# Two decoder blocks on eight cores: context loads in halves and earlier, the up bias summed outside TensorE, one relay for the down factor, a shorter fp4 rounding, and new orders on every engine

## The chip, the cores and the metric

The kernel runs on one Trainium2 chip, on 8 cores. Each core computes 2 of the 16 sequences; the cores exchange nothing. The metric is the device time of the slowest core in microseconds. A core has five engines with queues of their own: TensorE (PE; PEld is its weight load), VectorE (DVE), ScalarE (ACT), GpSimd (POOL) and SyncE (SP), which here only issues transfers. Each engine works through its list strictly in the order in which the program gives it, and waits for semaphores in that order too.

## The reference

`x` is (16, 112, 256), the context (16, 375, 256), all in float32. Six sublayers follow each other, each `x = x + f(layernorm(x))`:

```
a  causal attention, one head of 64, wq wk wv wo with biases
x  16 heads of 16: attention over x itself (112 keys) and over the context (375 keys),
   two softmaxes, mixed by sigmoid(g) per head, then Wo
f  h = x W_exp + b_exp;  h = butterfly(h, up);  h = gelu(h + up_bias)
   h = butterfly(h, down);  h W_con + b_con + down_bias          (hidden size 1024)
r  causal attention, 16 heads of 16, rotary positions
c  16 heads over the context, queries and keys rms-normed, no output product
m  fp4_linear(silu(fp4_linear(x, w_gate)) * fp4_linear(x, w_up), w_down)   (704 wide)
```

`butterfly` has 10 stages; stage k mixes the pairs of features whose index differs in bit k by 2x2 matrices. `fp4_linear` quantises both operands in blocks of 16 along the contracted axis: the scale is the block's largest magnitude / 6, and `x/scale` is rounded to the nearest of 0, 0.5, 1, 1.5, 2, 3, 4, 6.

## The kernel before, in words

**Loads.** SP issues all weights as packs of 128 rows, one transfer a pack, in the order first, attn, ctx, xaux, xown, up, down, fbias, cross, rope, fp4 (line 1719). `ctx` holds both sequences' contexts, `xaux` the context's key and value weights of sublayer x.

**Butterflies.** They are never applied to the tokens. They are folded into the weights next to them. Bits 0 to 6 lie inside a tile of 128 features, bits 7 to 9 across the 8 tiles. For `up`, POOL multiplies the low stages' coefficients into 128x128 blocks (`f_low`, line 1605) and the high ones into others (`high_blocks`, 1647); TensorE multiplies the low blocks with `W_exp` (`fold_up`, 474); ScalarE copies the result to `f_g0` (`fold_up_in`); SP moves it by eight transfers within the on-chip memory into an order in which the high bits lie inside a tile (`move_up`, line 1725, "the relay"); TensorE multiplies with the high blocks (`unfold_up`, 483), and ScalarE copies to `f_up`, which shares the memory of `f_g0`. A ninth tiny product does the same for the bias column (`unfold_bias`, 492: 8 products with one column). `down` goes the other way: `unfold_down` (500), a relay (`move_down`, 1733), `fold_down` (508), and a second relay back (1735), before `f_contract` (530) uses it.

**Quantisation.** Rounding x/scale to the fp4 grid adds and subtracts a power of two taken from the number's own exponent. DVE computes the scales, masks the exponent out of the bits (line 1440 for the weights, 1413 for the tokens) and multiplies (1442, 1414); POOL scales, adds, subtracts and multiplies back for the weights, in 6 chunks of 704 columns (1661 to 1668), and the same add, subtract, multiply for three of the four hidden halves (lines 269 to 271); DVE does the rest.

**Attention.** For x, TensorE computes scores (389), DVE their maxima (1319), TensorE turned scores with the maximum as a bias (410, 413), ScalarE the exponentials to one of 6 slots of `PT` (961), TensorE the weighted sums (437).

**The order.** Everything around the change is an order written out by hand: one list of calls for each engine at the end of `tensor`, `scalar`, `vector`, `gpsimd` and `sync`. Each call of TensorE's list names the PSUM bank (0 to 7) that it writes, and `take` makes it wait until the bank's last user has been read. Work of sublayers f, c and m that needs no token fills TensorE's list while a, x and r are computed.

## Time and profile before

| | us |
|---|---|
| runs of the kernel: median of 3 (lowest to highest) | 214.66 (214.16 to 215.03) |
| the profiled execution | 216.16 |
| its span, slowest core (others 208.6 to 212.6) | 214.4 |
| TensorE busy | 193.9 |
| DVE / ScalarE / POOL busy | 113.4 / 89.3 / 66.9 |
| TensorE idle before the first `unfold_up` | 5.6 |
| mean granted TensorE clock of that core | 0.921 |

A page of the profile shows one execution on the slowest core, from its first to its last instruction (the span); the execution's own time is a little longer. Busy times of engines overlap. Idle time is put down to what ended it. The granted clock is a share of 2.4 GHz; 0.50 is 1.2 GHz.

### The profile page before, as it was taken

How to read it: one execution, taken by the hardware profiler on the slowest of the kernel's cores; microseconds unless marked ns; L12 is line 12 of the kernel's file. 1: busy time of each engine (PE TensorE's matmuls, PEld its weight loads, DVE VectorE, ACT ScalarE, POOL GpSimd, SP SyncE). 2: the span in 40 equal slices, each digit the busy share in tenths (PEclk: the TensorE clock that was granted, in tenths of full speed). 3: DMA queues.
4: the chain of work that ended last, by engine and by line, in shares of the span. 5: the costliest groups of instructions: out<-in, count | busy, mean ns of one | idle time of the engine just before them, and what ended most of it. 6: DMA issues, size and time to landing. Idle time of an engine off the chain costs nothing.

```text
span 214.4 us, 3857 instructions; the slowest of 8 cores (208.6 to 214.4 us)
## 1 busy us (share of the span) xinstructions
PE 193.9 (90%) x1454; PEld 123.2 (57%) x1454; DVE 113.4 (53%) x239; ACT 89.3 (42%) x181; POOL 66.9 (31%) x63
## 2 busy tenths in 40 slices
PE   7869999999639999999999999999979998986874
PEld 2546664677137665576688778647555555543442
DVE  2422236979403977338455633767514147799900
ACT  3412221436503426573575755443355865511110
POOL 3200499172920642964857000000000000037400
PEclk9975888999966999999999999999999999999558
DMA  7999999502991029100000000000000000000000
GB/s 141 272 348 326 333 325 358 216 0 50 120 195 32 3 59 125 15 0 5 3 0 0 3 0 0 5 0 0 5 0 3 0 0 3 0 3 0 0 21 21
DMA packets 5713, 16.03 MB, mean 75 GB/s; under 512 B 640, under 2 KB 4288, under 8 KB 5056
## 3 DMA queue, kind: packets, MB, share of 16 engines
q1 hardware_dynamic: 5552, 15.52, 28.5%
q8 instruction: 12, 0.20, 0.4%
q10 hardware_dynamic: 144, 0.27, 0.4%
q14 instruction: 5, 0.04, 0.1%
HBM read 12.41 MB, written 0.23 MB: 59 GB/s over the span
## 4 chain that ended last, share of the span: by engine, by line
PE 73%; DVE 11%; DMA 5%; issue 4%; ACT 3%; POOL 1%; SPq 1%; ACTq 0%; DVEq 0%
PE PS L315 7%; PE PS L413 6%; PE PS L306 5%; PE PS L437 5%; DMA pk_xaux<-xaux 5%; PE PS L681 4%; PE PS L389 4%; PE PS L616 4%; PE PS L519 3%; PE PS L530 3%; DVE negmax L1319 2%; PE PS L500 2%; PE PS L569 2%; PE PS L465 2%; PE PS L483 2%
## 5 line engine op out<-in xcount | busy, mean ns | idle before, releaser
L961 ACT ACTIVATE PT<-PS 125x896 f32<-125x896 f32 (+1 forms) x32 | 28.8, 916 | 19.8 <-PE PS L437 7.0
L1319 DVE TENSOR_REDUCE negmax<-PS 112x4 f32<-112x448 f32 (+1 forms) x16 | 18.0, 1165 | 18.6 <-PE PS L389 18.5
L269 POOL TENSOR_TENSOR K<-K,V 112x352 f32<-112x352 f32 x3 | 2.7, 889 | 68.5 <-DVE V L1414 68.5
L1664 POOL TENSOR_TENSOR pk_xown<-pk_xown 128x704 f32<-128x704 f32 x6 | 10.0, 1673 | 26.6 <-DVE pk_xown L1442 26.6
L437 PE MATMUL PS<-PT,V 125*32 125x112 f32 (+1 forms) x512 | 16.1, 263 | 0.4 <-ACT PT L961 0.4
L437 PEld LDWEIGHTS PS<-PT,V 125*32 125x32 f32 (+1 forms) x512 | 11.6, 109 | 7.0 <-issue 4.9
L413 PE MATMUL PS<-Q,K 64*125 64x448 f32 (+1 forms) x64 | 14.6, 536 | 0.0
L681 PE MATMUL PS<-pk_down,d_lowA 128*112 128x256 f32 (+1 forms) x24 | 10.6, 595 | 3.0 <-ACT d_lowA L1080 1.7
L315 PE MATMUL PS<-pk_xaux,pk_ctx 128*125 128x256 f32 x24 | 10.2, 579 | 1.6 <-DMA pk_xaux<-xaux 1.6
L656 PE MATMUL PS<-pk_up,xnT 128*112 128x352 f32 x32 | 9.9, 463 | 1.4 <-ACT xnT L912 1.4
L1248 DVE TENSOR_TENSOR X<-PS,X 112x256 f32<-112x256 f32 x8 | 3.4, 423 | 14.5 <-PE PS L681 7.9
L483 PE MATMUL PS<-d_w,pk_up 128*128 128x128 f32 x32 | 5.8, 355 | 5.6 <-issue 5.6
L912 ACT ACTIVATE f_g<-PS 128x514 f32<-128x514 f32 (+1 forms) x8 | 4.8, 599 | 14.6 <-PE PS L483 10.3
L616 PE MATMUL PS<-Q,K 64*125 64x448 f32 x48 | 10.4, 557 | 0.0
L1666 POOL TENSOR_TENSOR pk_xown<-pk_xown 128x704 f32<-128x704 f32 x6 | 10.0, 1672 | 0.5
L389 PE MATMUL PS<-K,Q 32*112 32x487 f32 x64 | 9.7, 682 | 0.5 <-DVE negmax L1319 0.5
L1661 POOL TENSOR_TENSOR pk_xown<-pk_fp,m_sc 128x704 f32<-128x704 f32 x6 | 8.3, 1385 | 5.0 <-DVE m_sc L1433 4.3
L681 PEld LDWEIGHTS PS<-pk_down,d_lowA 128*112 128x112 f32 (+1 forms) x24 | 5.8, 267 | 6.8 <-issue 3.8
L483 PEld LDWEIGHTS PS<-d_w,pk_up 128*128 128x128 f32 x32 | 5.4, 261 | 7.5 <-issue 7.5
L912 ACT ACTIVATE pk_down<-PS 128x512 f32<-128x512 f32 x10 | 5.8, 598 | 8.3 <-PE PS L508 4.3
L1240 DVE TENSOR_SCALAR xn<-X,meanvar,rstd 112x256 f32<-112x256 f32 x12 | 5.6, 469 | 6.2 <-ACT rstd L908 6.1
L315 PEld LDWEIGHTS PS<-pk_xaux,pk_ctx 128*125 128x125 f32 x24 | 6.3, 285 | 4.3 <-issue 3.3
(207 smaller groups left out, 402.3 us busy)
## 6 DMA issues: line engine op xcount, KB each, us to landing
pk_up<-up SPq DMA_DIRECT2D x1, 2164.0 KB, 19.3
pk_down<-down SPq DMA_DIRECT2D x1, 2144.0 KB, 25.3
pk_fp<-fp SPq DMA_DIRECT2D x1, 2112.0 KB, 34.6
pk_down<-pk_down SPq DMA_DIRECT2D x16, 128.0 KB, 4.4
pk_xown<-xown SPq DMA_DIRECT2D x1, 1282.0 KB, 12.9
pk_up<-f_g SPq DMA_DIRECT2D x8, 128.5 KB, 5.6
pk_rope<-rope SPq DMA_DIRECT2D x1, 1024.0 KB, 29.0
pk_cross<-cross SPq DMA_DIRECT2D x1, 768.0 KB, 27.0
```

The source lines that it names most:

```text
L306: last = pe.matmul(PS[:, bank, 0:TC], w[:, k, m * 128:(m + 1) * 128], ctxT[:, b, k, :], start=k == 0, stop=k == KD - 1)
L315: last = pe.matmul(PS[0:KT, bank, 0:D], ctxT[:, b, k, t * KT:(t + 1) * KT], w[:, k, :], start=k == 0, stop=k == KD - 1)
L389: last = pe.matmul(PS[0:T, bank + i, 0:T + TC], Q[pair(i), b, m, 2 * (i % 2) + e, :], K[pair(i), b, m, :], start=True, stop=True)
L413: last = pe.matmul(PS[0:n, bank + i, 0:R * T], K[strip(i), b, m, at], Q[strip(i), b, m].rearrange("p r t -> p (r t)"), start=False, stop=True)
L437: last = pe.matmul(PS[32 * r:32 * r + 32, bank, (m * NS + i) * T:(m * NS + i + 1) * T], V[0:n, b, t, head(m, i, r), :], PT[0:n, slot, i, r ...
L483: last = pe.matmul(PS[:, bank, i * 128:(i + 1) * 128], f_wexp[:, t, k * 128:(k + 1) * 128], f_block[:, t * 128:(t + 1) * 128], start=True, ...
L616: last = pe.matmul(PS[0:KT, bank + i, 0:R * T], K[strip(i), b, m, keys(t)[0]], Q[strip(i), b, m].rearrange("p r t -> p (r t)"), start=True ...
L681: last = pe.matmul(PS[0:T, bank, 0:D], hqT[b][0:n, t, :], m_wdT[0:n, t, :], start=t == 0, stop=t == NTD - 1)
L912: act.activation(dst, src, ACT.Copy).then_inc(*bk.read(name))
L961: act.activation(PT[0:n, slot], PS[0:n, bk.at(name):bk.at(name) + NS, 0:R * T], ACT.Exp).then_inc(*bk.read(name))
L1319: last = v.tensor_reduce(negmax[:, b, :, at:at + 3:2], PS[0:T, bank:bank + 4, lo:hi], AX.X, ALU.max, negate=True)
L1664: gp.tensor_tensor(xr, xr, magic, ALU.add).then_inc(s("m_rounded"), 1)
```

## The change

- **Loads.** `ctx` goes in two halves, one a sequence, and `xaux` in two, keys and values; the order is first, keys, context 0, values, context 1, attn, xown, up, and on as before. Each product waits for its own half.
- **Up bias.** `unfold_bias` on TensorE is dropped. A table `f_path` (3 x 64 columns a row, 98 KB more in `up`) holds the high stages' coefficients by path; POOL multiplies them and the bias column (`bias_paths`), DVE sums 8 of each (`unfold_bias`). Since `f_up` overwrites that column, its copies wait for `f_paths`.
- **Down factor.** The high blocks' result is moved once; `fold_down` writes straight to `d_wcon`, and the relay back is gone.
- **Rounding.** ScalarE takes the magnitude times ROUND (`m_magnitudes`, `m_token_magnitudes`, `m_hidden_magnitudes`); DVE needs one operation instead of two for the weights (`m_powers`), and for tokens and hidden halves none, as the larger-than and the add or subtract are one operation (`rounded`). POOL rounds no hidden half any more; DVE does all four.
- **Orders.** All five lists are new. In TensorE's, the context products and `fold_up(0)` come earlier, all `unfold_down` but the first and all `fold_down` later, and the second hidden halves first. In POOL's, `f_low` comes ahead of `high_blocks`.

```diff
-    "xaux": (("x_wka", KD * D), ("x_wva", KD * D), ("x_bka", KD), ("x_bva", D), ("x_g", H)),
+    "xaux": (("x_wka", KD * D), ("x_bka", KD), ("x_wva", KD * D), ("x_bva", D), ("x_g", H)),
...
             def f_contract(b, half, bank):
-                pe.wait_ge(s("d_back"), 16 * NHT)
+                for j in range(2 * half, 2 * half + 2):
+                    pe.wait_ge(*bk.done(f"f_down{j}"))
...
             def unfold_up_out(k, half):
                 name = f"f_up{k}{half}"
-                copy(name, f_up[:, k, half * 512:(half + 1) * 512], PS[:, bk.at(name), :])
+                act.wait_ge(s("f_paths"), 3)
+                dst = f_up[:, k].rearrange("p (t i u) -> p u t i", t=NHT, u=8)[:, 4 * half:4 * half + 4]
+                copy(name, dst, PS[:, bk.at(name), :].rearrange("p (u t i) -> p u t i", u=4, t=NHT))
...
+            def m_magnitudes(c):
+                act.wait_ge(s("m_xr"), c + 1)
+                act.activation(m_magic, m_xr, ACT.Abs, scale=ROUND).then_inc(s("m_abs"), 1)
...
             def unfold_bias():
-                v.wait_ge(*bk.filled("f_hb"))
-                v.tensor_tensor(f_hb[:], PS[:, bk.at("f_hb"), 0:NHT], col["f_upb"], ALU.add).then_inc(*bk.read("f_hb"))
+                v.wait_ge(s("f_paths"), 3)
+                v.tensor_reduce(f_hb[:], f_path[:, 1], AX.X, ALU.add).then_inc(s("f_sums"), 1)
+                v.wait_ge(s("f_sums"), 1)
+                v.tensor_tensor(f_hb[:], f_hb[:], col["f_upb"], ALU.add).then_inc(s("f_hb"), 1)
...
+            def rounded(sem, done, dst, sc, xr, magic):
+                v.wait_ge(s(sem + "_abs"), 1)
+                v.scalar_tensor_tensor(out=xr, in0=magic, scalar=ROUND, in1=xr, op0=ALU.max, op1=ALU.add).then_inc(s(sem), 1)
+                v.wait_ge(s(sem), done + 1)
+                v.scalar_tensor_tensor(out=xr, in0=magic, scalar=ROUND, in1=xr, op0=ALU.max, op1=ALU.subtract).then_inc(s(sem), 1)
+                v.wait_ge(s(sem), done + 2)
+                v.scalar_tensor_tensor(out=dst, in0=xr, scalar=-1.0, in1=bcast(sc, 2, BLK), op0=ALU.mult, op1=ALU.mult).then_inc(s(sem), 1)
...
             def m_powers(c):
-                v.wait_ge(s("m_xr"), c + 1)
-                v.tensor_scalar(m_magic.bitcast(I32), m_xr.bitcast(I32), EXPONENT, None, ALU.bitwise_and).then_inc(s("m_powers"), 1)
-                v.wait_ge(s("m_powers"), 2 * c + 1)
-                v.tensor_scalar(m_magic, m_magic, 1.0, ROUND, ALU.max, ALU.mult).then_inc(s("m_powers"), 1)
+                v.wait_ge(s("m_abs"), c + 1)
+                v.tensor_scalar(m_magic, m_magic, ROUND, None, ALU.max).then_inc(s("m_powers"), 1)
...
+            def bias_paths(part):
+                sem = s("f_paths")
+                if part == 0:
+                    gp.wait_ge(s("ld_up"), 16)
+                    gp.tensor_tensor(f_path[:, 0], f_path[:, 0], f_path[:, 1], ALU.mult).then_inc(sem, 1)
+                    gp.wait_ge(sem, 1)
+                    gp.tensor_tensor(f_path[:, 0], f_path[:, 0], f_path[:, 2], ALU.mult).then_inc(sem, 1)
+                else:
+                    for j in range(4):
+                        gp.wait_ge(*bk.done(f"f_g{j}"))
+                    gp.wait_ge(sem, 2)
+                    gp.tensor_tensor(f_path[:, 1], f_path[:, 0], bcast(f_g0[:, :, D], 1, NHT), ALU.mult).then_inc(sem, 1)
...
+            whole("first")
+            load("xaux", "xkeys", 0, xkeys)
+            load("ctx", "ctx0", 0, KD * TC)
+            load("xaux", "xvalues", xkeys, pack["xaux"].shape[1])
+            load("ctx", "ctx1", KD * TC, NB * KD * TC)
+            for name in ("attn", "xown", "up", "down", "fbias", "cross", "rope", "fp4"):
+                whole(name)
```

The new lists around the two relays and in the tail (calls that the prediction speaks of; other calls stand between the lines marked so):

```
TensorE   spin  turn_tokens(a,0)  a_values(0)  a_project(0)  context_keys(x,0,1)  a_scores(0)
          context_values(x,0,1)  context_values(x,0,0)  a_turn(0)  context_values(x,1,1)  a_weighted(0) ...
          x_scores(0,0,0)  fold_up(3)  fold_up(1)  fold_up(2)  x_scores(0,0,1)  turn_tokens(x,1)  fold_up(0)
          x_project(1,q)  x_values(0)  x_scores(0,1,1)  x_project(1,k)  x_values(1)  turn_maxima(x,0)
          x_scores(1,1,1)  unfold_down(0)  x_turned_scores(0,0,2)  (0,0,3)  (0,0,1)  x_scores(1,1,0)
          unfold_up(0,1)  unfold_up(1,1)  x_turned_scores(0,1,0)  (0,0,0)  x_scores(1,0,0)
          x_turned_scores(0,1,3)  weighted x3  unfold_down(2)  x_turned_scores(0,1,1)  unfold_up(1,0)
          unfold_down(1)  unfold_down(3)  unfold_up(0,0)  x_scores(1,0,1)  x_turned_scores(0,1,2)
          weighted x4  turn_maxima(x,1)  weighted  context_keys(c,0,1)  fold_down(0) ...
          m_turn(0)  m_product(0,1)  m_product(0,0)  m_turn(1)  m_product(1,0)  m_product(1,1)
          m_turn_hidden(0,1)  m_turn_hidden(0,0)  m_down(0,0)  m_down(0,1)
          m_turn_hidden(1,0)  m_turn_hidden(1,1)  m_down(1,0)  m_down(1,1)
DVE       ... quotients(c,1)  norm(5,1)  m_tokens(1)  m_hidden(0,1)  m_tokens_rounded(1)  m_hidden(0,0)
          m_rounded(0,1)  m_hidden(1,0)  m_rounded(0,0)  m_hidden(1,1)  m_rounded(1,0)  m_rounded(1,1)
```

## Rows read from the trace of the kernel before

**Rows 1.** The page's head and its section on busy time (us, share, instructions).
```profile
span 214.4 us, 3857 instructions; the slowest of 8 cores (208.6 to 214.4 us)
PE 193.9 (90%) x1454; PEld 123.2 (57%) x1454; DVE 113.4 (53%) x239; ACT 89.3 (42%) x181; POOL 66.9 (31%) x63
```

**Rows 2.** The waits of TensorE: in total, times, longest, in us.
```profile
PE PS L483 <- issue: 5.6, 1, 5.6
```

**Rows 3.** Stretches: length, busy us and instructions by engine, granted clock, DMA share, GB/s.
```profile
13.00:23.00 10.00, 10.00 (x25) 6.55 (x26) 2.91 (x9) 1.22 (x7) 0.00 (x0) 0.50 1.02 338
29.00:37.00 8.00, 8.00 (x33) 3.27 (x31) 4.29 (x7) 1.41 (x3) 7.61 (x10) 0.82 1.05 357
...
57.00:62.50 5.50, 0.00 (x0) 0.00 (x0) 1.15 (x1) 0.92 (x1) 2.82 (x3) 0.84 1.13 147
62.50:67.70 5.20, 5.16 (x24) 3.96 (x24) 0.00 (x0) 1.19 (x2) 0.00 (x0) 0.51 0.51 121
...
90.00:140.00 50.00, 50.00 (x449) 36.43 (x446) 27.52 (x57) 27.81 (x61) 19.37 (x14) 1.00 0.01 2
...
194.00:197.30 3.30, 1.47 (x6) 0.83 (x6) 3.09 (x8) 0.36 (x1) 2.68 (x3) 1.00 0.00 0
197.30:211.00 13.70, 11.19 (x29) 6.62 (x29) 6.16 (x13) 1.54 (x5) 2.52 (x4) 0.50 0.03 8
```

**Rows 4.** The timeline around the relays (start, length, engine, line, out<-in).
```profile
50.23 0.61 ACT L912 ACTIVATE f_g<-PS 128x514 f32<-128x514 f32 x1
50.87 6.37 SPq L1725 DMA_DIRECT2D pk_up<-f_g  x8
57.40 5.95 SPq L1733 DMA_DIRECT2D pk_down<-pk_down  x8
62.54 3.75 PE L483 MATMUL PS<-d_w,pk_up 128*128 128x128 f32 x16 [5.63 <-issue]
77.44 5.14 SPq L1735 DMA_DIRECT2D pk_down<-pk_down  x8
```

**Rows 5.** Transfers: chain of waits; timeline of issues; the page's issues, us to landing.
```profile
3.09 9.70 DMA pk_xaux<-xaux
...
7.77 0.74 SPq L1719 DMA_DIRECT2D pk_fp<-fp  x1
...
pk_up<-up SPq DMA_DIRECT2D x1, 2164.0 KB, 19.3
pk_fp<-fp SPq DMA_DIRECT2D x1, 2112.0 KB, 34.6
pk_down<-pk_down SPq DMA_DIRECT2D x16, 128.0 KB, 4.4
```

**Rows 6.** The timeline: POOL's low blocks of the up factor.
```profile
27.78 5.42 POOL L1605 TENSOR_TENSOR f_lowA<-f_lowA,pk_up 128x64 f32<-128x64 f32 x5
```

**Rows 7.** TensorE's groups by line and shape: busy us, mean ns, idle before.
```profile
L413 PE MATMUL PS<-Q,K 64*125 64x448 f32 (+1 forms) x64 | 14.6, 536 | 0.0
L500 PE MATMUL PS<-pk_down,d_w 128*128 128x256 f32 x16 | 4.4, 396 | 0.0
L492 PE MATMUL PS<-pk_up,d_w 128*128 128x1 f32 x16 | 1.9, 252 | 0.0
```

**Rows 8.** Groups by line: the weights' rounding on POOL, ScalarE's exponentials.
```profile
L961 ACT ACTIVATE PT<-PS 125x896 f32<-125x896 f32 (+1 forms) x32 | 28.8, 916 | 19.8 <-PE PS L437 7.0
L1664 POOL TENSOR_TENSOR pk_xown<-pk_xown 128x704 f32<-128x704 f32 x6 | 10.0, 1673 | 26.6 <-DVE pk_xown L1442 26.6
```

**Rows 9.** The tail: groups of DVE and POOL, then the timeline of the last operations.
```profile
L1412 DVE SCALAR_TENSOR_TENSOR K<-pk_down,t_sc 112x352 f32<-112x352 f32 x2 | 1.7, 842 | 0.1
L269 POOL TENSOR_TENSOR K<-K,V 112x352 f32<-112x352 f32 x3 | 2.7, 889 | 68.5 <-DVE V L1414 68.5
...
202.92 0.52 DVE L271 TENSOR_TENSOR V<-K,t_sc 112x352 f32<-112x352 f32 x1
211.67 0.42 DVE L1248 TENSOR_TENSOR X<-PS,X 112x256 f32<-112x256 f32 x1 [7.87 <-PE PS L681]
```

More of the change, by code:

```diff
@@ L485, in unfold_up @@
                 last.then_inc(*bk.full(f"f_up{k}{half}"))
-            def unfold_bias(bank):
-                pe.wait_ge(s("f_block"), 3)
-                pe.wait_ge(s("f_moved"), 16 * NHT)
-                take("f_hb", bank)
-                for t in range(NHT):
-                    last = pe.matmul(PS[:, bank, t:t + 1], f_block[:, t * 128:(t + 1) * 128], f_wexp[:, t, D:D + 1], start=True, stop=True)
-                last.then_inc(*bk.full("f_hb"))
             def unfold_down(j, bank):
@@ L737, in tensor @@
+            weighted("x", 0, 0, 1, 2)
+            weighted("x", 0, 0, 2, 0)
+            unfold_down(2, 0)
+            x_turned_scores(0, 1, 1, 2)
             unfold_up(1, 0, 0)
+            unfold_down(1, 1)
+            unfold_down(3, 0)
             unfold_up(0, 0, 1)
-            x_scores(1, 1, 0, 2)
-            unfold_up(1, 1, 0)
-            unfold_up(0, 1, 1)
-            fold_down(1, 0)
-            fold_down(3, 1)
-            fold_down(0, 0)
-            x_scores(1, 0, 0, 2)
-            unfold_bias(1)
@@ new lines, in tensor @@
+            x_turned_scores(1, 0, 3, 0)
+            fold_down(2, 3)
+            fold_down(3, 4)
+            x_turned_scores(1, 0, 1, 0)
+            x_turned_scores(1, 1, 0, 4)
+            x_turned_scores(1, 0, 2, 6)
+            x_turned_scores(1, 0, 0, 0)
+            turn_gate_up(1, 0, 3)
+            x_turned_scores(1, 1, 3, 6)
+            open_sums("x", 1, 0, 0)
+            open_sums("x", 1, 1, 1)
+            weighted("x", 1, 0, 0, 5)
+            turn_values("x", 0, 3)
+            x_turned_scores(1, 1, 1, 4)
@@ new lines, in tensor @@
+            fold_down(1, 6)
+            output("x", 0, x_wo, 3)
+            weighted("x", 1, 0, 1, 2)
+            weighted("x", 1, 0, 2, 4)
+            weighted("x", 1, 0, 3, 1)
+            weighted("x", 1, 1, 0, 3)
+            weighted("x", 1, 1, 1, 2)
+            weighted("x", 1, 1, 2, 0)
+            weighted("x", 1, 1, 3, 5)
+            context_values("c", c_wv, 1, 0, 0)
+            turn_sums("x", 1, 4)
+            turn_gate_up(1, 2, 1)
+            turn_tokens("f", 2, 0, 3)
+            context_values("c", c_wv, 1, 1, 0)
@@ L1578, in vector @@
             m_tokens(0)
+            m_tokens_rounded(0)
             quotients("c", 1)
@@ L1582, in vector @@
             m_tokens(1)
+            m_hidden(0, 1)
+            m_tokens_rounded(1)
             m_hidden(0, 0)
-            m_hidden(0, 1)
+            m_rounded(0, 1)
             m_hidden(1, 0)
+            m_rounded(0, 0)
             m_hidden(1, 1)
+            m_rounded(1, 0)
             m_rounded(1, 1)
@@ L1717, in sync, with load, whole @@
                 sp.dma_start(X[:, b, :], a["x"][b]).then_inc(s("ld_x%d" % b), 16)
-            for name in ("first", "attn", "ctx", "xaux", "xown", "up", "down", "fbias", "cross", "rope", "fp4"):
-                sp.dma_start(pack[name][:], a[name]).then_inc(s("ld_" + name), 16)
+            def load(name, part, lo, hi):
+                sp.dma_start(pack[name][:, lo:hi], a[name][:, lo:hi]).then_inc(s("ld_" + part), 16)
+            def whole(name):
+                load(name, name, 0, pack[name].shape[1])
+            xkeys = KD * D + KD
+            whole("first")
[5 more added lines that the diff above has]
+                whole(name)
             def move_up():
@@ L1806, in low_indices, with high_indices @@
         yield k, pair, row, column
-def high_indices(up):
+def high_indices(which):
     row, u, other = np.arange(128)[:, None, None], np.arange(NHT)[None, :, None], np.arange(NHT)[None, None, :]
-    new, old = (other, row // 16) if up else (row // 16, other)
-    p = row % 16 * NHT + u
+    new, old = {"f_high": (other, row // 16), "d_high": (row // 16, other), "f_path": (u, other)}[which]
+    p = row if which == "f_path" else row % 16 * NHT + u
     for j in range(HIGH):
```

675 lines of the change are left out of this document (332 added, 343 removed).

## The prediction

> **What bounds the kernel now.** The page's first lines come first: TensorE is busy 193.9 of 214.4 us, DVE 113.4, so the gain must come from TensorE: from its work, its idle time or its clock [rows 1]. The waits of TensorE say where it is idle: 5.6 us ahead of one matmul of line 483 (`unfold_up`) are the longest by far [rows 2]. The stretches say what its clock was [rows 3]: 0.50 (the 1.2 GHz level) in 13 to 23 us, right after it had idled for the load; a mean of 0.82 in 29 to 37; idle in 57 to 62.5 and 0.51 until 67.7; full (the 2.4 GHz level) from there to 194, over 50 us of gapless work among it; in 194 to 197.3 it was busy for 1.47 of 3.3 us, and then had 0.50 until 211. A microsecond at 0.50 loses half of what it would have done: about 5 us lost at the front, 2.6 after the relay, 5 in the tail.
>
> The timeline around the long wait gives its cause [rows 4]. ScalarE copies the last folded tiles at 50.23, SP issues the eight relay transfers from 50.87, and TensorE's first `unfold_up` matmul starts at 62.54: 11.7 us for a relay. I use this matmul as the anchor: what happens ahead of it, and how much TensorE work lies behind it.
>
> **Ahead of the anchor.** `fold_up(0)` stood late in TensorE's order (it ends at 50); now it stands right behind the third block of x scores. I walk TensorE's new list with the durations of its own rows. Loads first: `xaux`, with 2.37 MB up to its end, landed at 3.09 + 9.70 = 12.8 [rows 5]. The new order has the same bytes up to the end of `attn`, now behind them: 12.8 for `attn`, and at the 338 GB/s of 13 to 23 us [rows 3] back from there about 12.0 for the second context half, 10.8 for the values' weights, 9.6 for the first half and 8.5 for the keys' weights. TensorE then has context products from about 9.6 instead of 12.9, and its worst idle is about 1 us at 12.7, where `a_turn(0)` needs a bank that DVE empties only behind `a_values(0)`, which waits for `attn`. Whether the clock still falls there I leave open: up to 5 us of TensorE time. `f_low` on POOL starts with `up` at 4.32 + 19.3 = 23.6 and now runs ahead of `high_blocks`: after a first short operation five of 5.42 us in all [rows 6], ready at 29.4. All four `fold_up` are through by about 36 at full clock, by 41 at the worst.
>
> But the relay is issued on the SP queue behind all loads, and `fp4`, the last, lands at 7.77 + 34.6 = 42.4; `xaux`, `up` and `fp4` land in their order of issue, at 12.8, 23.6 and 42.4 [rows 5]. The 98 KB of `f_path` add 0.3. I therefore let the relay's data start at 42.7, wherever between 36 and 42 it is issued, and give it 9.6 us, as the back relay took (issue 77.44 to 82.58, median landing 4.4 us: about 87 [rows 4, 5]); the ends are 7.1 (1.05 MB at the 147 GB/s of 57 to 62.5 us [rows 3]) and 11.7. The anchor goes from 62.54 to 52.3: **-10.2 us** (-8 to -15).
>
> The Trainium skill has a rule here that speaks against issuing early ("DMA: Bandwidth & Descriptors", section "Queues, rings and completion order"): each DMA engine takes the descriptors of a ring in order. By that rule 52.3 stands; if the relay could overtake `fp4`, it would be 36 + 11.7 = 47.7 and the sum 4.6 us lower. No row of before has a relay behind a load.
>
> TensorE reaches the anchor at 46.5 at full clock, later by what 0.82 or 0.50 takes ahead of it: a wait of 0 to 6 us is left, and it hides whatever the front loses. I expect 2 to 5 us, with even odds that the clock falls again as in [rows 3]; half of the 2.6 us lost before comes back: **-1.0**.
>
> **TensorE work behind the anchor.** Ahead of it before, behind it now: three `unfold_down` (line 500: 4.4 us for 4 calls, [rows 7]) and two turned scores (line 413: 14.6 us for 16 calls, with their bias 0.95 each); the other way one block of x scores of 1.0. Together +3.9. `unfold_bias`, 1.95 us of one-column matmuls [rows 7], goes: **+1.9** net. The 0.45 us wait for a bank near it goes too: **-0.4**. Its replacement is three POOL operations of about 0.3 us each and a DVE reduction of 64 elements, at some 41 to 45 us; ScalarE's first `unfold_up` copy needs them only at 53. They hide; without that cover they cost 1.5.
>
> **The second relay.** `unfold_down(1..3)` now run some 10 us behind the anchor, and ScalarE copies the last at about 65 (behind `m_magnitudes(1)`, which waits for POOL). SP issued the same relay from 57.40 before, and its last piece was issued at 63.35 and landed some 3 us later, 8.5 us in all [rows 4]: now 73.5. TensorE comes to `fold_down(0)` at 70.9, counted as above. That is a wait that did not exist: **+2.5** (0 to 5), and for the clock behind it **+1.0** (0 to 2.6). The third relay, `d_back`, is gone: it held nobody, since `f_contract` came 27 us later, and is worth nothing.
>
> **The quantisation of the fp4 weights.** Per chunk DVE gives up one of two operations of 0.53 us, and ScalarE takes one of 704 columns, below the 0.92 of its 896 columns [rows 8]: 0.76. POOL's 1.39, 1.67, 1.67 and 1.40 stay (line 1664 in [rows 8]), so a cycle is at least 1.39 + 0.76 + 0.53 + 4.74 = 7.4 us. It is off TensorE's path: by my walk `turn_gate_up` asks for the fourth chunk at 93 and POOL has it at 92. But `m_magnitudes` stands in ScalarE's line with exponentials queued behind it, `m_powers` in DVE's with `x_maxima(1,0,0)`: where POOL is late, TensorE waits now. For that and other small waits of an order with less idle time: **+1.4** (0 to 4).
>
> **The tail.** Before, DVE's chain ran from 184.5 to 203.44 and TensorE needed 8.2 us more at half clock [rows 3, 9]. POOL had three of the four roundings (0.89 us an operation), and DVE's own were slower beside it: 0.84 us for 352 columns of line 1412, where the last rounding operation, with POOL idle, took 0.52 [rows 9]. Now DVE does all: per half 2.2 us up to the scaled values and 1.7 for three rounding operations, and 2.8 for batch 1's tokens: 4 x 3.9 + 2.8 = 18.4, so it ends at 202.9, no sooner. ScalarE's share (0.4 us a half) lies beside the next half's DVE work; for tokens 0 it stands in the chain and replaces two operations with their gaps, 0.66. What changes is TensorE: both halves of batch 0 are down by then, and after the last rounding a turn, a copy and 3 us of matmuls at full clock are left, ending at 206.5, or 209.5 at half clock, against 211.67. Against it: `m_tokens_rounded(1)` now stands behind `m_hidden(0,1)`, so batch 1 is turned at 189.5, not 187.97, and TensorE idles 2.4 us there. I take 208.3: **-3.3** (-5 to +1).
>
> **Sum.** -10.2 - 1.0 + 1.9 - 0.4 + 2.5 + 1.0 + 1.4 - 3.3 = -8.1. The profiled execution took 216.16 us, 1.8 more than its span: 208.1 now. The median of the runs is 214.66, 1.5 below that execution: **206.5**, of its own 204 to 209.5.
>
> **Rivals.**
> A, no wait is left (chance 0.17): the relay is quicker (7.1 us) or TensorE arrives with it, the second relay is met by a TensorE that runs later, the clock holds. Then 2.5 + 1.0 + 1.6 less: 201.5 to 203. For it: every front delay is absorbed. Against it: two 1 MB relays on one queue.
> B, the waits move instead of going (0.20): the relay takes 11.7 us behind `fp4` (+2.1), the clock falls at both relays (+1.6 +1.6), and the tail gives nothing because the clock falls there as before (+3.3): less some slack, 211 to 214. For it: the clock fell after each idle stretch in [rows 3].
> C, the other side (0.09): POOL's quantisation becomes the bound through ScalarE's line. POOL waited 26.6 us for DVE's powers before [rows 8]; now it waits for a place in two lines. At 9.9 us a cycle, 2.5 over the 7.4 I count, five cycles hold TensorE for 12.5 us: 219. It decides from 9.3 us on; below that the kernel is still faster. Against it: ScalarE was busy only 28 of the 50 us of the middle [rows 3].
> D, the change doesn't bring TensorE forward at all (0.04): `attn`, loaded later, holds DVE's line, and the whole first block runs as late as before; 214.
>
> 0.5%, about what can be told from no change here, is 1.1 us: faster below 213.6, slower above 215.7. The forecast (0.50), A and nearly all of B are faster: 0.85; the rest of B with D is 0.06; C is 0.09. The range leaves out C and the last of B: 201.8 to 212.5.
>
> **What would show it.** First `unfold_up` matmul near 52 with a wait of 2 to 5 us ahead of it, and SP's first relay issue by 42 (step wrong if the data don't start behind `fp4`); a wait ahead of the first `fold_down` (line 508) of 2 to 3 us; no clock of 0.50 in 13 to 23; gaps between POOL's chunks under 3 us; DVE gapless from batch 1's tokens to the last rounding, and the last matmul within 6.5 us of it. The forecast is wrong if the anchor lies beyond 56, or if exponentials wait behind `m_magnitudes`.

## The result, and the profile after

The changed kernel takes 205.03 us (median of 4 runs, 204.84 to 206.33), the kernel before 214.41 on the same chip (4 runs, 212.91 to 215.03): a ratio of 0.956, with a 95% interval of 0.951 to 0.962. Ratios and their intervals leave out executions in which the cores of one die ran longer at a lower granted clock; medians take all runs of a kernel. The prediction was 206.5 us with a range of 201.8 to 212.5. The profiled execution took 204.93 us with a span of 203.1 on its slowest core, against 214.4 before [rows 1].

From its page: the head, the busy times, and the granted clock in 40 slices of the span:

```profile
span 203.1 us, 3815 instructions; the slowest of 8 cores (197.4 to 203.1 us)
PE 180.3 (89%) x1438; PEld 115.7 (57%) x1438; DVE 107.8 (53%) x231; ACT 98.1 (48%) x193; POOL 60.5 (30%) x57
...
PEclk9999999999699999999999999999999999999878
```

The span is 11.3 us shorter and TensorE's busy time 13.6: more of it is at full clock, and 1.95 us of one-column matmuls are gone. The waits of TensorE (what it waited for: us in total, times, longest us), to be read against [rows 2]:

```profile
PE PS L472 <- issue: 3.1, 1, 3.1
PE PS L489 <- DMA pk_down<-pk_down: 2.6, 1, 2.6
...
PE PS L626 <- DVE xn L1434: 1.9, 1, 1.9
...
PE PS L399 <- ACT f_g L893: 0.6, 2, 0.3
```

L472 is the first `unfold_up` matmul, the anchor of the prediction (line 483 before): its wait fell from 5.6 to 3.1. L489 is `fold_down(0)`, which had no such wait before. L626 is a wait of the tail, and L399 comes up again below. The stretches, against [rows 3]:

```profile
core 1: us, PE busy (x) PEld busy (x) DVE busy (x) ACT busy (x) POOL busy (x), PEclk, DMA share, GB/s
13.00:23.00 10.00, 8.10 (x40) 5.04 (x40) 3.80 (x12) 2.74 (x9) 2.13 (x3) 1.00 0.99 338
29.00:37.00 8.00, 8.00 (x44) 4.86 (x44) 5.79 (x10) 3.26 (x8) 6.08 (x11) 1.00 1.03 359
52.00:55.50 3.50, 3.50 (x16) 3.40 (x16) 2.16 (x3) 1.11 (x1) 0.00 (x0) 0.52 0.00 0
74.40:77.10 2.70, 0.07 (x2) 0.04 (x1) 1.73 (x5) 0.00 (x0) 0.00 (x0) 1.00 0.30 61
192.00:195.00 3.00, 3.00 (x8) 2.16 (x8) 2.86 (x7) 0.50 (x1) 0.00 (x0) 0.50 0.00 0
```

Both lower clocks of the front (0.50 in 13 to 23, 0.82 in 29 to 37) are gone. Two stretches at 0.50 are left: 3.5 us behind the first relay, 3 us in the tail (before: 5.2 and 13.7). The timeline around the two relays (start, us, engine, line, operation, idle time before it), against [rows 4]:

```profile
37.59 5.12 SPq L1784 DMA_DIRECT2D pk_up<-f_g  x8
...
51.97 3.62 PE L472 MATMUL PS<-d_w,pk_up 128*128 128x128 f32 x16 [3.10 <-issue]
...
54.12 1.11 ACT L893 ACTIVATE f_g<-PS 128x512 f32<-128x512 f32 x1 [5.23 <-PE PS L472]
...
67.24 0.60 ACT L893 ACTIVATE pk_down<-PS 128x512 f32<-128x512 f32 x1 [0.24 <-PE PS L481]
...
67.92 5.67 SPq L1791 DMA_DIRECT2D pk_down<-pk_down  x8
...
77.06 1.13 PE L489 MATMUL PS<-pk_down,d_lowA 128*128 128x256 f32 x4 [2.62 <-DMA pk_down<-pk_down]
```

The anchor moved from 62.54 to 51.97. The relay takes 14.4 us from issue to use, 2.7 more than before. The copy of the unfolded factor takes 1.11 us where that of the down factor takes 0.60. The transfers (KB each, median us from issue to landing), against [rows 5]:

```profile
pk_fp<-fp SPq DMA_DIRECT2D x1, 2112.0 KB, 39.0
...
pk_up<-f_g SPq DMA_DIRECT2D x8, 128.0 KB, 7.5
```

`fp4` was issued at 9.01 and landed at 48.0, not at 42.4: while the relay ran. The tail, with TensorE's matmuls and DVE's last rounding operation, against [rows 3, 9]:

```profile
191.78 4.68 PE L663 MATMUL PS<-pk_down,d_lowA 128*112 128x256 f32 x12 [0.91 <-ACT d_lowA L1072]
...
194.68 0.52 DVE L1434 SCALAR_TENSOR_TENSOR V<-K,t_sc 112x352 f32<-112x352 f32 x1
...
196.39 0.80 PE L650 MATMUL PS<-pk_base,V 112*128 112x112 f32 x6
...
197.42 3.00 PE L663 MATMUL PS<-pk_down,d_lowA 128*112 128x256 f32 x12 [0.24 <-ACT d_lowA L1072]
```

The 12 matmuls of `m_down` take 4.68 us for batch 0, where part of them ran at half clock, and 3.00 for batch 1 at full. The turns at 196.39 had their data since 195.20; TensorE was still in the slowed `m_down` of batch 0.

By stages, with two borders, the anchor and the first turn of the fp4 tokens (181.62 before, 174.67 now). The slowest core is core 2 before and core 1 now; the last column has the mean of the eight cores in the same two executions:

| stage | predicted | slowest core | mean of eight |
|---|---|---|---|
| up to the anchor | -10.2 | -10.6 | -12.2 |
| anchor to the first turn of the tokens | +5.4 | +3.6 | +1.8 |
| from there to the end of the span | -3.3 | -4.3 | -1.7 |
| sum | -8.1 | -11.3 | -12.1 |

The last stage shows why the two differ. Before, it took 32.8 us on core 2 and 29.1 to 29.9 on the seven others; the 13.7 us at half clock stand in core 2's tail alone, the others had 3.4.

The medians of the runs differ by 9.4 us and the two spans by 11.3. The profiled execution of before, at 216.16 us, lay 1.5 us above the median of its first three runs (214.66), which the prediction had taken off, and 1.75 above the median of four (214.41); the one of now lies at its median. So the forecast of 208.1 for the profiled execution is 3.2 us too high, and the one for the median 1.5.

### The profile page after: what moved, and what is told of

Read it like the earlier page. It is cut to its first block, busy times and chain, and to the rows that moved or that the text cites. A ratio compares the mean times of both kernels' runs of the same rounds, so it can differ in the third digit from the quotient of the medians.

```text
span 203.1 us, 3815 instructions; the slowest of 8 cores (197.4 to 203.1 us)
## 1 busy us (share of the span) xinstructions
PE 180.3 (89%) x1438; PEld 115.7 (57%) x1438; DVE 107.8 (53%) x231; ACT 98.1 (48%) x193; POOL 60.5 (30%) x57
## 4 chain that ended last, share of the span: by engine, by line
PE 75%; DMA 7%; DVE 5%; issue 5%; SPq 4%; ACT 3%; ACTq 0%; DVEq 0%
PE PS L402 5%; PE PS L426 5%; DMA pk_attn<-attn 5%; PE PS L598 5%; PE PS L304 5%; PE PS L295 4%; PE PS L663 4%; PE PS L512 4%; PE PS L378 4%; PE PS L500 4%; PE PS L638 2%; PE PS L472 2%; SPq L1791 2%; DMA pk_down<-pk_down 2%; PE PS L489 2%
## 5 line engine op out<-in xcount | busy, mean ns | idle before, releaser
L942 ACT ACTIVATE PT<-PS 125x896 f32<-125x896 f32 (+1 forms) x32 | 29.1, 915 | 14.8 <-PE PS L402 4.8
L1704 POOL TENSOR_TENSOR pk_xown<-pk_xown 128x704 f32<-128x704 f32 x6 | 10.1, 1679 | 23.1 <-DVE pk_xown L1456 23.1
L426 PEld LDWEIGHTS PS<-PT,V 125*32 125x32 f32 (+1 forms) x512 | 11.9, 109 | 6.2 <-issue 5.3
L426 PE MATMUL PS<-PT,V 125*32 125x112 f32 (+1 forms) x512 | 15.0, 261 | 0.0
L893 ACT ACTIVATE f_g<-PS 128x514 f32<-128x514 f32 (+1 forms) x8 | 6.8, 850 | 7.9 <-PE PS L472 6.1
L1706 POOL TENSOR_TENSOR pk_xown<-pk_xown 128x704 f32<-128x704 f32 x6 | 10.2, 1708 | 0.5
L1445 DVE TENSOR_REDUCE m_sc<-pk_fp 128x44 f32<-128x704 f32 x6 | 5.3, 881 | 9.0 <-POOL pk_fp L1708 7.5
L663 PE MATMUL PS<-pk_down,d_lowA 128*112 128x256 f32 (+1 forms) x24 | 7.7, 475 | 1.1 <-ACT d_lowA L1072 1.1
L378 PE MATMUL PS<-K,Q 32*112 32x487 f32 x64 | 8.7, 612 | 0.0
L472 PE MATMUL PS<-d_w,pk_up 128*128 128x128 f32 x32 | 5.8, 350 | 3.1 <-issue 3.1
L1708 POOL TENSOR_TENSOR pk_fp<-pk_xown,m_sc 128x704 f32<-128x704 f32 x6 | 8.3, 1386 | 0.5
L638 PEld LDWEIGHTS PS<-pk_up,xnT 128*112 128x112 f32 x32 | 5.5, 177 | 5.0 <-ACT xnT L893 1.7
L472 PEld LDWEIGHTS PS<-d_w,pk_up 128*128 128x128 f32 x32 | 5.5, 260 | 4.6 <-issue 4.5
L887 ACT ACTIVATE logvar<-meanvar,eps 112x1 f32<-112x1 f32 x12 | 3.5, 293 | 9.2 <-DVE meanvar L1241 9.2
## 6 DMA issues: line engine op xcount, KB each, us to landing
pk_xown<-xown SPq DMA_DIRECT2D x1, 1282.0 KB, 13.1
```

Source lines behind the costliest of these rows:

```text
L378: last = pe.matmul(PS[0:T, bank + i, 0:T + TC], Q[pair(i), b, m, 2 * (i % 2) + e, :], K[pair(i), b, m, :], start=True, stop=True)
L426: last = pe.matmul(PS[32 * r:32 * r + 32, bank, (m * NS + i) * T:(m * NS + i + 1) * T], V[0:n, b, t, head(m, i, r), :], PT[0:n, slot, i, r ...
L472: last = pe.matmul(PS[:, bank, i * 128:(i + 1) * 128], f_wexp[:, t, k * 128:(k + 1) * 128], f_block[:, t * 128:(t + 1) * 128], start=True, ...
L638: last = pe.matmul(PS[0:T, bank + gu, 0:FH], xnT[:, k, tokens(b)], m_wgu[:, k, gu * FF + h * FH:gu * FF + (h + 1) * FH], start=k == 0, sto ...
L663: last = pe.matmul(PS[0:T, bank, 0:D], hqT[b][0:n, t, :], m_wdT[0:n, t, :], start=t == 0, stop=t == NTD - 1)
L893: act.activation(dst, src, ACT.Copy).then_inc(*bk.read(name))
```

## Experiments

All are timed against the kernel before on the same chip; "the changed kernel" was run again beside the second group.

**The early `fold_up(0)` alone.** The kernel before, with the fourth fold and its copy right behind the third:

```diff
             fold_up(3, 6)
             unfold_down(1, 0)
+            fold_up(0, 6)
...
             unfold_down(0, 4)
-            fold_up(0, 6)
```

> The kernel before with one call moved: fold_up(0) and its copy stand right behind fold_up(3). Theory (the start of the first relay carries most of the gain): the last folded tile is copied by about 43 us instead of 50.8, the relay has landed by 55, TensorE reaches unfold_up at 57 without its 5.6 us wait and keeps its clock, which gives back 2.6 more: about 206.5 us, ratio 0.962. Rival (the gain is spread over all parts, or the relay lands no sooner because SP's queue is still busy with the loads): at most 3 us, ratio 0.985 or more.

Measured: 210.15 us, ratio 0.986 (0.980 to 0.991), 3 us less. On the profiled core, core 6, the first relay was issued at 39.84, 11.0 us sooner than in [rows 4]. The longest wait of its TensorE:

```profile
PE PS L410 <- DVE bias L1332: 4.4, 1, 4.4
```

The timeline:

```profile
39.84 5.25 SPq L1725 DMA_DIRECT2D pk_up<-f_g  x8
...
47.84 0.89 DVE L1429 TENSOR_REDUCE m_sc<-pk_fp 128x44 f32<-128x704 f32 x1 [4.16 <-DMA pk_fp<-fp]
...
50.22 1.36 DVE L1332 TENSOR_TENSOR bias<-shift,pk_base 128x448 bf16<-128x448 f32 x1
...
51.63 0.40 PE L410 MATMUL PS<-bias,select 64*125 64x448 bf16 x2 [4.43 <-DVE bias L1332]
...
59.33 2.05 PE L483 MATMUL PS<-d_w,pk_up 128*128 128x128 f32 x16
```

The wait for the relay is gone, and another of 4.4 us stands ahead of turned scores, for their bias. DVE has it late because it stood 4.2 us for `fp4`, which landed at 47.8 here, with the relay issued beside it. The other seven cores issued the relay at 41.1 to 44.5, had `fp4` at 42.2 to 43.8, and show no such wait: there TensorE has no idle time ahead of `unfold_up` and starts it at 55.2 to 58.5, where all eight cores of before started at 59.5 to 63.5. There its relay had landed 2.8 us before (54.3 against 57.2 on core 0). What is left to the changed kernel's 50.0 (mean of its eight cores) has to come out of the work ahead of `unfold_up`, not out of the relay.

That so little of it reaches the time has a second cause, in the tail. The cores end at 201.8 to 204.7 us, but cores 1 and 6 at 208.0 and 208.9. These two have half clock for 13.7 us from 191 or 192 us on, the others for 3.4 us or, on core 7, not before the last microsecond. Core 1, then core 0:

```profile
192.00:200.00 8.00, 6.53 (x16) 3.81 (x16) 5.07 (x11) 0.95 (x3) 2.05 (x3) 0.50 0.05 14
...
192.00:200.00 8.00, 6.14 (x22) 3.42 (x20) 3.87 (x9) 0.95 (x3) 0.88 (x2) 0.83 0.05 14
```

So an early relay alone is worth 3 us of the slowest core's time, and more on most cores: the median core of an execution is some 6 us shorter than before. How the rest of the anchor's move divides between the order of the work, the loads and the clock at the front, this run doesn't show.

**The loads as before.** The changed kernel, with `ctx` and `xaux` loaded whole and behind `attn`:

```diff
-            load("xaux", "xkeys", 0, xkeys)
-            load("ctx", "ctx0", 0, KD * TC)
-            load("xaux", "xvalues", xkeys, pack["xaux"].shape[1])
-            load("ctx", "ctx1", KD * TC, NB * KD * TC)
-            for name in ("attn", "xown", ...
+            for name in ("attn", "ctx", "xaux", "xown", ...
```

> The changed kernel with the loads of before (attn, then the whole ctx, then the whole xaux), all lists as changed. Theory (whatever the front loses is absorbed by the wait for the first relay, whose data end with the load stream): TensorE idles and runs at half clock until about 23 us, the wait of 3.1 us before unfold_up is gone, the anchor stays within 2 us of 52: +0 to +1.5 us, about 206. Rival (the early halves are worth what they bring at the front): +4 to +5 us, 209.5.

Measured: 206.05 us, ratio 0.970 (0.965 to 0.974), against 0.956 for the changed kernel in another group. Its longest wait of TensorE:

```profile
PE PS L295 <- DMA pk_xaux<-xaux: 4.5, 1, 4.5
```

TensorE loses 4.5 us at the load, and the relay is issued at 41.64 instead of 37.59, 4 us later. But `unfold_up` starts at 52.94, 1.0 later, with no wait ahead of it: on the slowest cores 3 of the 4 us came out of a wait that was there anyway. Over the eight cores less is absorbed: the relay is issued 4.3 us later (mean 41.1 for 36.9) and `unfold_up` starts 2.7 later (52.7 for 50.0). The loads in halves are worth 1 us by the medians, 2.9 by the ratios; with the two measured in different groups, no closer figure can be given.

**The one-column matmuls back.** The changed kernel, with the eight products of `unfold_bias` computed once more ahead of a block of x scores, their result unused:

```diff
+                if extra:
+                    for t in range(NHT):
+                        pe.matmul(PS[:, bank, t:t + 1], f_block[:, t * 128:(t + 1) * 128], f_wexp[:, t, D:D + 1], start=True, stop=True)
```

> The changed kernel with the eight one-column products of the bias put back on TensorE (their result unused), ahead of x_scores(1,0,1). Theory: a wait of 2.6 us for the second relay stands behind them, so their 1.95 us are absorbed there: 0 to +0.5 us. Rival (as my prediction counted them, in full): +1.9 us, 207. If the one-column products also let the clock fall, as the granted clock on other cores of the kernel before suggests, more.

Measured: 203.94 us, ratio 0.959 (0.952 to 0.966), the changed kernel's within its interval. TensorE's wait at the second relay shrank from 2.6 to 1.3 us:

```profile
PE PS L492 <- DMA pk_down<-pk_down: 1.3, 1, 1.3
```

Over the eight cores the mean wait is 1.1 us, for 2.2 in the changed kernel. The matmuls went into that wait. Taking 1.95 us of TensorE's work away ahead of a relay that TensorE then waits for brought nothing by itself.

**The big load behind the relay.** The changed kernel, `fp4` issued behind the first relay:

```diff
-            for name in (..., "cross", "rope", "fp4"):
+            for name in (..., "cross", "rope"):
...
             move_up()
+            whole("fp4")
             move_down()
```

> The changed kernel with the fp4 load issued by SP behind the eight transfers of the first relay instead of ahead of them. Theory A (relay and load share the engines): the relay, issued at 37.6, lands by 48 instead of 52, unfold_up starts without its 3.1 us wait and without the loss of clock (1.7), but fp4 lands near 53 instead of 48, and m_magnitudes(0) then holds ScalarE for some 3 us: -1 to -2 us, about 203.5. Rival B (the relay would have gone ahead of fp4 anyway): anchor unchanged at 52, fp4 later: +1 to +4 us.

Measured: 211.72 us, ratio 0.992 (0.987 to 0.998): 6.7 us slower than the changed kernel by the medians, 7.7 by the ratios of the two groups. Neither expectation had what holds it. The longest wait of TensorE:

```profile
PE PS L378 <- DVE negmax L1326: 6.5, 1, 6.5
```

And the timeline of SP, TensorE and DVE:

```profile
37.53 5.22 SPq L1784 DMA_DIRECT2D pk_up<-f_g  x8
...
49.61 2.02 PE L472 MATMUL PS<-d_w,pk_up 128*128 128x128 f32 x16 [0.79 <-issue]
...
54.35 0.89 DVE L1445 TENSOR_REDUCE m_sc<-pk_fp 128x44 f32<-128x704 f32 x1 [7.81 <-DMA pk_fp<-fp]
...
58.24 2.24 DVE L1326 TENSOR_REDUCE negmax<-PS 112x4 f32<-112x448 f32 x2
```

The relay did land sooner: 12.1 us from issue (37.53) to use (49.61) instead of 14.4, and over the eight cores 11.9 (11.8 to 12.1) instead of 13.1 (11.9 to 14.4). But DVE stands at `m_scales(0)` for 7.8 us until `fp4` lands at 54.3, with the x maxima of TensorE's path queued behind it in its line. The load was needed early not for what it computes but because of its place in DVE's line.

**The load round the relay.** What DVE needs first stays ahead: two of the six chunks ahead of the relay, four behind it.

```diff
+            load("fp4", "fp4a", 0, 2 * FF)
...
             move_up()
+            load("fp4", "fp4b", 2 * FF, pack["fp4"].shape[1])
             move_down()
```

> The changed kernel with the fp4 load in two parts: chunks 0 and 1 of 6 as before, ahead of the first relay in the queue, chunks 2 to 5 issued behind it. Theory A (the relay shares the transfer engines with the load and not more): the relay then has only what is left of the smaller load beside it and lands at some 46 to 48 instead of 51 us; TensorE arrives at 48.9, so its wait of 3.1 us and the half clock behind it (1.7 us) go: 2 to 4.5 us less. DVE's m_scales(0) has its chunk by 42 and holds nobody, unlike with the whole load behind the relay. Rival B: the relay's landing is set by its own issue and packets, whatever is beside it: no change (within 0.5). Rival C: chunk 2 lands so late, some 60 us, that DVE's m_scales(2) holds the x maxima queued behind it: 1 to 4 us more.

The changed kernel beside it:

> The changed kernel once more, so that the runs beside it have a time of the same chip to stand against: 204.5 to 206.5 us. TensorE's anchor (first matmul of the unfolding behind the first relay) at 52, a wait of 2.6 us for the second relay at 74 to 77.

Measured: the changed kernel 205.13 us (ratio 0.956, 0.943 to 0.969), this one 203.84 (0.950, 0.940 to 0.960). The difference of 1.3 us is inside the intervals, but the means over the eight cores of each trace agree with it: `unfold_up` starts at 49.4 to 51.4 in the changed kernel (mean 50.15, mean wait ahead of it 1.7 us) and at 47.9 to 50.5 in this one (mean 48.92, wait 0.6). The relay of this kernel:

```profile
pk_up<-f_g SPq DMA_DIRECT2D x8, 128.0 KB, 5.1
```

A piece of the relay lands 5.1 us after its issue (median) instead of 7.5, and on the mean of the eight cores it is 11.9 us from issue to use instead of 13.0. With less of the load under way beside it, the relay is quicker; that the two share the transfer engines is the likely reason. The expected 2 to 4.5 us were too much: they rest on the 3.1 us wait of one core, the slowest; over the eight there was 1.7 to be had.

**The copies with a permuted destination.** The changed kernel, with these four copies written in plain order (the factor is then in another order):

```diff
-                dst = f_up[:, k].rearrange("p (t i u) -> p u t i", t=NHT, u=8)[:, 4 * half:4 * half + 4]
-                copy(name, dst, PS[:, bk.at(name), :].rearrange("p (u t i) -> p u t i", u=4, t=NHT))
+                copy(name, f_up[:, k, half * 512:(half + 1) * 512], PS[:, bk.at(name), :])
```

> The changed kernel with the four copies behind unfold_up written in plain order, without the permutation of their destination (what f_up holds is then in another order). Theory: the strided destination is what makes them 1.10 instead of 0.60 us and what TensorE's three waits of 0.25, 0.33 and 0.47 us there come from; the copies fall to 0.6 us each, the waits go, and the span shrinks by 0.5 to 1.0 us. Rival: the copies shrink but the time stands, since the wait for the second relay takes up what comes sooner (then that wait, 2.6 us on the profiled core, grows by the same 0.5 to 1.0).

Measured: 204.58 us, ratio 0.953 (0.946 to 0.960), 0.5 less than the changed kernel beside it, which the intervals can't tell from nothing. The first of the copies in its timeline:

```profile
52.57 0.60 ACT L893 ACTIVATE f_g<-PS 128x512 f32<-128x512 f32 x1 [4.75 <-PE PS L472]
```

and its wait at the second relay:

```profile
PE PS L489 <- DMA pk_down<-pk_down: 3.1, 1, 3.1
```

The permutation is what doubles the copy. TensorE's three waits for these copies are gone, and the wait for the second relay is longer by 0.5 us here (3.1 for 2.6) and by 0.3 on the mean of the eight cores (2.7 for 2.4), as the rival had it.

**Other work ahead of the second relay.** The changed kernel, with ScalarE's copies of the folds in the same new order:

```diff
-            fold_down(0, 3)
             turn_sums("x", 0, 6)
             x_turned_scores(1, 1, 2, 4)
             x_turned_scores(1, 0, 3, 0)
-            fold_down(2, 3)
+            fold_down(0, 3)
             fold_down(3, 4)
+            fold_down(2, 3)
```

> The changed kernel with the first matmul that needs the second relay moved behind work that doesn't: the turned sums and two turned scores (about 2.3 us of TensorE work) go ahead of fold_down(0), ScalarE's copies in the same order. Theory: the wait of 2.6 us at the second relay is on the path and this work fills it: 1.5 to 2.3 us less in all. Rival 1: what comes behind (the exponentials on ScalarE or a chain on DVE) holds TensorE next, and the gain is under 0.5 us. Rival 2: the fold of the down factor is itself wanted sooner by POOL, whose chunks of the fp4 weights then come later, and the time goes up by 0.5 to 1.

Measured: 202.05 us, ratio 0.940 (0.928 to 0.951), 3.1 us less than the changed kernel beside it. The matmul in its timeline:

```profile
76.41 3.01 PE L489 MATMUL PS<-pk_down,d_lowA 128*128 128x256 f32 x12
```

No idle time stands ahead of it; seven of the eight cores have none and the eighth 0.39 us, where the changed kernel beside it had 1.8 to 2.8 on each. With both edits (below) no core has any. The wait that the change had brought, 2.4 us on the mean, was on the path in full. The gain is larger than the wait, and the clock has part in it: in the changed kernel beside it cores 0, 1, 2 and 7 had 0.50 for 3.4 us right behind this wait, and here no core has.

**Both edits.**

> The changed kernel with two edits at once: the turned sums and two turned scores ahead of fold_down(0) at the second relay, and the fp4 load in two parts round the first relay. Theory: the two waits are in different places and each was on the path, so the gains add: 3.1 and 1.3 us (measured one by one) make some 4.4 us less than the changed kernel's 205.1, 200.7 us. Rival: TensorE reaches the second relay sooner by what the first edit gives, while the relay itself hangs on POOL and ScalarE (magnitudes in front of the copies), so that part of the wait comes back: 201.5 to 202.5 us.

Measured: 199.97 us, ratio 0.936 (0.928 to 0.943): by the ratios 4.4 us less than the changed kernel of the group before, for 3.1 + 1.3 expected. The gains add.

**TensorE kept busy in the tail.** Both edits, and matmuls on zeros into a free bank where TensorE idled:

```diff
             m_product(0, 0, 0)
+            spin(7, 512, 5)
             m_turn(1, 6)
...
             m_product(1, 1, 0)
+            spin(6, 512, 5)
             m_turn_hidden(0, 1, 6)
             m_turn_hidden(0, 0, 7)
+            spin(3, 512, 5)
```

> The kernel with both edits, and idle stretches of TensorE in the tail filled with matmuls on zeros into a free bank, 7 ahead of the turn of batch 1's tokens, 6 ahead of the first turn of hidden values and 3 behind it (their result is not used). Theory A: the granted clock of 0.50 that some cores show in one stretch of 3.5 to 4 us of the tail (192 to 195 on core 1 of the changed kernel, 186 to 189 on core 7 of its repeat) follows the idle 1.5 to 1.9 us ahead of it; with the gaps filled the clock stays 1.00 from 175 to the end on every core and the end comes 0.8 to 1.7 us sooner on the cores that had it. Rival B: the DVE chain sets the end and hides the half clock; no change within 0.3 us. Rival C: the fill comes in the way of the turns and costs 0.5 us or more.

Measured: 197.54 us, ratio 0.924 (0.917 to 0.930), 2.4 us less than with both edits alone. The kernel with both edits in the tail, 184 to 188 and 188 to 192 us:

```profile
184.00:188.00 4.00, 2.35 (x11) 1.82 (x12) 3.76 (x10) 1.33 (x4) 0.00 (x0) 0.85 0.00 0
188.00:192.00 4.00, 3.82 (x15) 2.21 (x13) 2.20 (x5) 0.41 (x2) 0.00 (x0) 0.72 0.00 0
```

With the fill:

```profile
184.00:188.00 4.00, 3.53 (x20) 2.41 (x19) 3.79 (x10) 1.33 (x4) 0.00 (x0) 1.00 0.00 0
188.00:192.00 4.00, 3.86 (x20) 2.36 (x19) 1.83 (x5) 0.95 (x3) 0.00 (x0) 1.00 0.10 29
```

and its timeline there:

```profile
186.14 3.00 PE L663 MATMUL PS<-pk_down,d_lowA 128*112 128x256 f32 x12 [0.26 <-ACT d_lowA L1075]
189.03 0.52 DVE L1437 SCALAR_TENSOR_TENSOR V<-K,t_sc 112x352 f32<-112x352 f32 x1
189.06 1.15 PE L650 MATMUL PS<-pk_base,V 112*128 112x112 f32 x6
```

DVE's line is the same, but `m_down` of batch 0 takes 3.00 instead of 4.68 us and the last turns wait for DVE, no longer for TensorE. From the last rounding to the end of the span it is 6.5 us (189.5 to 196.0) instead of 8.0. The clock stays up, as expected: from 165 us to each core's own end its mean is 1.00 on six cores and 0.98 on cores 3 and 6, where it falls 0.9 us before the end, against 0.89 to 0.94 on all eight without the fill. The gain is above the 0.8 to 1.7 us expected, which counted one slow stretch a core; without the fill cores 1 and 4 had two of 3.4 us in the tail. This is the fastest version here.

**Batch 1's tokens rounded first.** Both edits, `m_tokens_rounded(1)` ahead of `m_hidden(0, 1)`:

> The kernel with both edits, and DVE rounding batch 1's tokens ahead of the powers of batch 0's second half of hidden values. Theory: batch 1's tokens are turned 0.7 to 1.5 us sooner, TensorE's wait of 1.9 us ahead of that turn shrinks as much, but DVE's line of operations from the last normalisation to the last rounding has the same length and sets the end: no change within 0.3 us. Rival: TensorE's products of batch 1 are what DVE waits for on the cores whose clock fell, and the end comes up to 1 us sooner.

Measured: 200.80 us, ratio 0.939 (0.932 to 0.945), no difference from both edits alone. The waits in the tail:

```profile
PE PS L638 <- ACT xnT L893: 2.1, 1, 2.1
...
PE PS L626 <- DVE f_g L1475: 0.8, 1, 0.8
```

The turn's wait fell from 1.9 to 0.8 us and one of 2.1 stands behind it: the wait moved.

**The rounding of batch 0 on POOL again.** Both edits, and:

```diff
-            m_rounded(0, 1)
+            m_hidden_powers(0, 1)
             m_hidden(1, 0)
-            m_rounded(0, 0)
+            m_hidden_powers(0, 0)
```

with the six rounding operations in POOL's line.

> The kernel with both edits, and the rounding of batch 0's two halves of hidden values (three operations each, of 0.52 us on DVE) given back to POOL, as the kernel before had it for three of its four roundings. DVE's line loses 6 x 0.55 = 3.3 us of own work. Theory: POOL needs 0.89 us for each and DVE's operations beside it are slower (0.84 beside 0.52 us), so 5.3 us of POOL cost DVE about 2 us: the end comes 1 to 1.5 us sooner. Rival: DVE loses as much beside POOL as it gives up, and waits where its line needs what POOL has: no gain or up to 1 us more, which would say that taking POOL out of the tail was right.

Measured: 204.93 us, ratio 0.959 (0.950 to 0.967): 5.0 us slower than both edits alone. The timeline of the tail:

```profile
178.41 6.65 PE L638 MATMUL PS<-pk_up,xnT 128*112 128x352 f32 x16 [0.65 <-ACT xnT L893]
182.73 0.53 DVE L1475 TENSOR_TENSOR pk_down<-PS,pk_down 112x352 f32<-112x352 f32 x1 [3.09 <-PE PS L638]
185.25 0.93 POOL L1717 TENSOR_TENSOR K<-K,V 112x352 f32<-112x352 f32 x1 [2.73 <-DVE V L1482]
187.48 1.10 DVE L1430 SCALAR_TENSOR_TENSOR K<-V,K 112x352 f32<-112x352 f32 x1
188.30 0.77 PE L650 MATMUL PS<-pk_base,V 112*128 112x112 f32 x6 [3.24 <-issue]
196.86 4.31 PE L663 MATMUL PS<-pk_down,d_lowA 128*112 128x256 f32 x12
```

Three things add. DVE, without its rounding, stands idle for 3.09 us behind the products of batch 1; the second half's magnitudes, queued behind them, reach POOL only at 185.25. TensorE turns that half 3.5 us later than with both edits alone (188.30 against 184.75). And TensorE idles longer and has half clock in three places (6.65 instead of 4.96, 5.70 instead of 4.68, 4.31 instead of 3.00). The two DVE operations beside POOL's last took 0.81 and 1.10 instead of 0.53 and 0.52, 0.9 us together: the slowing that I had priced at 2 us is the small part. Where DVE rounds by itself, that work fills the wait for TensorE.

## Why the prediction was right, and where its steps were not

**The anchor: right in its number, wrong in two steps that cancel.** 52.3 was predicted and 51.97 measured, with SP's issue at 37.59 and a wait of TensorE within the 2 to 5 us. But I let the relay's data start when `fp4` had landed, at 42.7, and `fp4` landed at 48.0, with the relay under way: from there to the relay's end at 51.9 are 3.9 us, where I had put the relay's shortest at 7.1. And I gave the relay alone 9.6 us, read off the back relay of the down factor, whose last piece landed at 88.0, not at 87. This relay takes longer: with the early `fold_up(0)`, on the seven cores that had `fp4` when they issued it or within 1.3 us, its last piece landed 11.2 to 11.4 us after its first issue, and 42.7 + 11.3 would have been 54.0. Started earlier and slower, it came out alike on the slowest core, and that is luck: over the eight cores `unfold_up` starts at 48.8 to 52.0, on the mean at 50.0, with a mean wait of 1.9 us. The rule of the Trainium skill that I cited ("DMA: Bandwidth & Descriptors", section "Queues, rings and completion order": each DMA engine takes the descriptors of a ring in order) doesn't mean what I drew from it, that the relay waits until the load is done: the load landed at 48.0 where 42.4 was due, and the relay, issued 29 us behind it, by 51.9, so the two overlapped, and the measurement decides. The four folds were through at 36.9, as said for full clock.

**The clock.** The 0.50 of 13 to 23 us is gone, which I had left open; so is the 0.82 of 29 to 37, which I had only counted as something the wait would hide. Behind the anchor 3.5 us ran at 0.52, so 1.7 us are lost instead of 2.6: -0.9 for -1.0.

**Work behind the anchor: right.** The +3.9 and the -1.95 are matmuls that stand in the trace as counted. The one-column matmuls' return cost nothing measurable, since it shrank the next wait: counted as one sum with the second relay's wait this is right, as separate terms each would mislead. `f_hb`, the sum that replaces them, is computed at 46 and hidden.

**The second relay: the wait right, the clock missed.** +2.5 predicted, 2.62 measured on the profiled core. The +1.0 for a clock that falls behind it didn't come on this core: 1.00 from 74.4 on. On others it did: 0.51 in 71.7 to 75.1 on core 2 of the same execution, and on four cores of the repeat. The run with other work ahead of `fold_down(0)` shows the wait as wholly on the path: 2.4 us on the mean of the cores, and 3.1 us gained.

**The other small waits: a miss in what they are.** +1.4 was for POOL's quantisation being late in the lines of ScalarE and DVE. POOL did wait, up to 7.7 us between operations and 23.1 in all, where I had said under 3:

```profile
POOL pk_xown L1704 <- DVE pk_xown L1456: 23.1, 6, 7.7
```

No wait of TensorE is put down to it. What TensorE did wait for were the four permuted copies, 1.05 us in three places (0.25, 0.33, 0.47). I took them at the 0.60 us of a plain copy, in a step that I had costed at nothing. As measured the terms of the stage are -0.9 + 1.9 - 0.4 + 2.6 + 0 + 1.05 = +4.3, for +5.4 predicted; the stage itself came to +3.6, so 0.7 us are not accounted for.

**The tail: right in kind, 1.0 us too small on the slowest core.** DVE is gapless from 177.78 to 195.20, as said, and the last matmul ends 5.2 us behind it. Its line is 17.4 us, not 18.4: the mis-sized term is the half of hidden values, 3.9 us, which is (17.4 - 2.8) / 4 = 3.65. From the last rounding to the end of the span it is 7.9 us instead of 11.0, at half clock for part of `m_down`. I read the tail of before from core 2, and took its long half clock for the rule: it was that core's alone, and on the mean of the eight the tail gives 1.7 us. The run with POOL says that giving DVE all the rounding is worth more than the arithmetic of the operations, because POOL's way makes TensorE wait and lose its clock.

**The rivals.** A (no wait left) didn't come, and the two edits that take the waits away reach 199.97, below its 201.5. B's quicker fall of the clock came in part: once behind the first relay and once in the tail, and on other cores behind the second relay. C's cycle of POOL's chunks was long in places without holding TensorE, and no exponential waited behind `m_magnitudes`. D fell at the first row: the anchor moved by 10.6 us.

## What to carry to other kernels

A relay pulled ahead is worth only what the work around it can follow: alone it gave 3 us, and with the rest of the change 9.4. A time that the slowest core sets can hide what the others gained: compare all cores before you price a part. After such a change look for the wait that it makes at the next relay and put work there that needs nothing of it (3.1 us here), and look at who is queued behind the instruction that waits for a delayed load: a load moved out of a relay's way cost 6.7 us through the DVE line and gave about 1.3 us, inside the intervals but seen in the mean over eight cores, when the chunks needed first stayed ahead. In a tail where one engine paces the others, idle time of TensorE costs twice, in the wait and in the clock behind it: 16 matmuls on zeros took 2.4 us off.
